# Gathers issued one item earlier, the shared weights' rest on VectorE, a reordered routing stage and plain accumulating transfers

## What was changed

In the expert stage, from item 4 on, the gather of item m + 4 is issued before GpSimd waits for the output of item m, not behind the add of item m. The 16 shared tiles, whose rows stand one after another in the output, are added by plain transfers that accumulate, not by indirect ones. In the routing stage the rest of the shared weights is computed by VectorE. The output projection runs two groups ahead instead of one and alternates between two PSUM banks of its own; the normalization is cut in two, so that the next group's residual add and statistics stand ahead of the picking of experts, and the square root ahead of the exponential.

```diff
...
-                def split_shared(q):
-                    for n, (rows, cols) in enumerate(PIECES_OF_W):
-                        pool.wait_ge(sh_hi, q * len(PIECES_OF_W) + n + 1)
-                        nc.gpsimd.tensor_tensor(sh_parts[q][1][0:rows, cols], wbuf[0][0:rows, cols],
-                                                sh_parts[q][0][0:rows, cols].bitcast(F32), ALU.subtract)\
-                            .then_inc(sh_lo, 1)
...
-                split_shared(0)
-                scatter(0)
-                split_shared(1)
-                for it in range(1, NGRP - 1):
+                for it in range(NGRP - 1):
                     scatter(it)
...
                 for m in range(NI):
+                    if m >= FIRST:
+                        gather(pool, m + XB)
                     wait_alone(pool, d_out, m + 1)
                     if m:
                         wait_alone(pool, added, m * 16)
 
-                    pool.indirect_dma_start(
+                    kind, t = item(m)
+                    if kind == "shared":
+                        pool.dma_start(out_rows[:, t, :], dsc[m % AB], accum_op=ALU.add).then_inc(added, 16)
+                    else:
+                      pool.indirect_dma_start(
                         out=out, out_offset=bass.IndirectOffsetOnAxis(ap=slot_tok[:, column(m):column(m) + 1], axis=0),
                         in_=dsc[m % AB], in_offset=None, compute_op=ALU.add,
                         bounds_check=T - 1, oob_is_err=False).then_inc(added, 16)
-                    if m + XB == FIRST:
-                        pool.wait_ge(tok_ready, 2)
-                    gather(pool, m + XB)
+                    if m < FIRST:
+                        if m == 0:
+                            pool.wait_ge(tok_ready, 2)
+                        gather(pool, m + XB)
...
-                    for n, j in enumerate(OUT_ORDER):
-                        if it:
-                            pe.wait_ge(y_out, (it - 1) * KD + n + 1)
-                        if j == 1:
-                            wait_for(pe, r_sub, it - 1)
-                        elif j == 0:
-                            wait_for(pe, pos_read, it - 1)
+                    for j in range(KD):
+                        wait_for(pe, y_out, it * KD + j - 1)
                         for k in range(KD):
-                            last = nc.tensor.matmul(psum[:, j, :], woT[:, k, j * P:(j + 1) * P],
+                            last = nc.tensor.matmul(psum[:, 2 + j % 2, :], woT[:, k, j * P:(j + 1) * P],
                                                     oT[:, it % 2 * KD + k, :], start=(k == 0), stop=(k == KD - 1))
                         last.then_inc(y_mm, 1)
...
-                    if it:
-                        pe.wait_ge(h2t_out, it * KD)
+                    wait_for(pe, h2t_out, it * KD)
...
                 def turn_h(it):
-                    pe.wait_ge(x1_done, it * GT + GT)
                     for t in range(GT):
                         pe.wait_ge(h2_ready, it * GT + t + 1)
...
-                    if it + 1 < NGRP:
-                        pe.wait_ge(y_out, (it + 1) * KD + 3)
+                    wait_for(pe, r_sub, it)
...
-                    if it + 1 < NGRP:
-                        pe.wait_ge(y_out, (it + 1) * KD + 4)
+                    wait_for(pe, pos_read, it)
...
                 output_projection(0)
                 turn_y(0)
+                output_projection(1)
                 for it in range(NGRP):
-                    output_projection(it + 1)
                     turn_h(it)
+                    turn_y(it + 1)
                     logits(it)
-                    turn_y(it + 1)
+                    output_projection(it + 2)
                     positions(it)
...
-                    for n, j in enumerate(OUT_ORDER):
-                        act.wait_ge(y_mm, it * KD + n + 1)
-                        nc.scalar.activation(yT[:, j, :], psum[:, j, :], ACT.Identity, bias=boga[:, j, b:b + 1],
+                    for j in range(KD):
+                        act.wait_ge(y_mm, it * KD + j + 1)
+                        nc.scalar.activation(yT[:, j, :], psum[:, 2 + j % 2, :], ACT.Identity, bias=boga[:, j, b:b + 1],
                                              scale=modT[:, GA, j, b:b + 1]).then_inc(y_out, 1)
+
+                def deviation(it):
+                    if it >= NGRP:
+                        return
+                    act.wait_ge(l2_var, it + 1)
+                    nc.scalar.activation(std3, var3, ACT.Sqrt).then_inc(l2_std, 1)
 
                 act.wait_ge(bg_ready, 1)
                 keep_y(0)
+                deviation(0)
+                keep_y(1)
+                round_shared(0)
                 for it in range(NGRP):
-                    if it < HALVES:
-                        round_shared(it)
-                    act.wait_ge(l2_var, it + 1)
-                    nc.scalar.activation(std3, var3, ACT.Sqrt).then_inc(l2_std, 1)
-                    keep_y(it + 1)
                     act.wait_ge(h2t_mm, it + 1)
                     if it:
                         act.wait_ge(lg_mm, it)
                     for k in range(KD):
                         nc.scalar.copy(h2T[:, k, :], psum[:, T_BANKS + k, :]).then_inc(h2t_out, 1)
+                    deviation(it + 1)
                     act.wait_ge(r_sub, it + 1)
                     nc.scalar.activation(lexp[:, :, :], lsub, ACT.Exp).then_inc(r_exp, 1)
+                    keep_y(it + 2)
+                    if it + 1 < HALVES:
+                        round_shared(it + 1)
...
-                def normalize(it):
+                def rest_of_shared(q):
+                    for n, (rows, cols) in enumerate(PIECES_OF_W):
+                        dve.wait_ge(sh_hi, q * len(PIECES_OF_W) + n + 1)
+                        nc.vector.tensor_tensor(sh_parts[q][1][0:rows, cols], wbuf[0][0:rows, cols],
+                                                sh_parts[q][0][0:rows, cols].bitcast(F32), ALU.subtract)\
+                            .then_inc(sh_lo, 1)
+
+                def add_and_measure(it):
                     if it >= NGRP:
                         return
-                    b = it // HB
                     x_of = [xs[:, it % 2 * GT + t, :] for t in range(GT)]
                     dve.wait_ge(x3_in[it % 2], (it // 2 + 1) * 16)
...
                     dve.wait_ge(l2_v, it * N2 + 2 * GT)
                     nc.vector.tensor_scalar(var3, mv3[:, :, 1], EPS, None, ALU.add).then_inc(l2_var, 1)
+
+                def normalize(it):
+                    if it >= NGRP:
+                        return
+                    b = it // HB
+                    x_of = [xs[:, it % 2 * GT + t, :] for t in range(GT)]
                     dve.wait_ge(l2_std, it + 1)
...
                 nc.vector.tensor_copy(slot_tok[:, E:NI], tile_tok[:, :]).then_inc(tok_ready, 1)
+                add_and_measure(0)
                 normalize(0)
+                rest_of_shared(0)
                 for it in range(NGRP):
+                    add_and_measure(it + 1)
                     pick(it)
                     normalize(it + 1)
                     place(it)
+                    if it + 1 < HALVES:
+                        rest_of_shared(it + 1)
...
```

More of the change, by code:

```diff
@@ L884, in build @@
         dest = sb("dest", [P, GT, TOPK], scope=scope)
-        OUT_ORDER = (2, 3, 1, 0)
         T_BANKS = 4
```

## What the kernel has to compute

```python
x = x + ga * attention(h)                # ends with out @ w_out.T + b_out
h = _layernorm(x) * (1 + cb) + sb
logits = h @ gate_w.T                    # 64 experts
topk_w, topk_idx = top_k(softmax(logits), 6)
# position of each (token, k) within its expert; valid if position < CAP = 128
buf[eid, pos] = h[token]                 # 64 x 128 rows of 512
g = silu(buf @ w_gate); u = buf @ w_up   # F = 352
d = (g * u) @ w_down
y[token] += topk_w * d                   # over a token's 6 experts
gs = silu(h @ sh_gate.T); us = h @ sh_up.T     # 704 = two halves of 352
y = y + gs * us @ sh_down.T
x = x + gb * y
```

## Where the time went without the edit

| | |
|---|---|
| time, median of 3 | 1741.62 us |
| the profiled execution's own time | 1742.04 us |
| its span | 1740.3 us |
| TensorE (PE) busy | 1428.6 us, 82% |
| VectorE (DVE) busy | 839.7 us, 48% |
| ScalarE (ACT) busy | 602.1 us, 35% |
| GpSimd (POOL) busy | 398.7 us, 23% |
| chain that ended last: PE / DMA / DVE / POOL | 32% / 14% / 9% / 4% |
| granted TensorE clock, mean | 0.907 of full speed |

### Its profile

How to read it: one execution, slowest core, us unless ns; L and a number is a source line. 1 busy time by engine, 2 the same in 40 slices (tenths; PEclk the granted TensorE clock), 3 DMA queues, 4 the chain that set the end, 5 groups by cost and what they waited for, 6 DMA issues and landing times.

```text
span 1740.3 us, 25422 instructions
## 1 busy us (share of the span) xinstructions
PE 1428.6 (82%) x8884; PEld 998.0 (57%) x8884; DVE 839.7 (48%) x1663; ACT 602.1 (35%) x1315; POOL 398.7 (23%) x338
## 2 busy tenths in 40 slices
PE   6699989989999977552986878787797879787897
PEld 3256656656566634342964665566574647564666
DVE  5256646656656726763243343344443434343442
ACT  3155646646656722120122222121222222222221
POOL 0011010110110020757522222223222222122221
PEclk9899999999999987765998999899998989898999
DMA  7541332422422065043166676766766676667742
GB/s 266 134 98 56 74 86 57 98 64 80 98 62 62 2 234 193 10 140 124 27 186 213 197 234 207 223 197 206 245 198 208 190 242 203 222 189 219 242 105 37
DMA packets 83432, 257.88 MB, mean 148 GB/s; under 512 B 14176, under 2 KB 14560, under 8 KB 73952
## 3 DMA queue, kind: packets, MB, share of 16 engines
q1 hardware_dynamic: 61840, 212.77, 36.8%
q0 software_dynamic: 21456, 43.35, 12.8%
HBM read 186.99 MB, written 33.98 MB: 127 GB/s over the span
## 4 chain that ended last, share of the span: by engine, by line
PE 32%; DMA 14%; DVE 9%; issue 4%; POOL 4%; ACT 1%; POOLq 0%; DVEq 0%; ACTq 0%; SPq 0%
DMA xe<-h_dram,slot_tok 13%; PE psum L1198 13%; PE psum L1238 8%; PE psum L1203 6%; POOL out L1092 3%; PE psum L1187 2%; PE psum L1115 1%; DVE arena L1501 1%; POOL slot_dram L1069 1%; PE psum L1149 1%; ACT guT_hi L1319 1%; DVE x_mod L1374 1%; DVE arena L1506 1%; DVE arena L1378 1%; PE psum L1217 1%
## 5 line engine op out<-in xcount | busy, mean ns | idle before, releaser
L1198 PE MATMUL psum<-wbuf,arena 128*128 128x352 f32 x1024 | 362.6, 502 | 0.0
L1092 POOL DMA_INDIRECT out<-arena,slot_tok x80 | 134.6, 1683 | 635.7 <-DVE arena L1506 371.8
L1198 PEld LDWEIGHTS psum<-wbuf,arena 128*128 128x128 f32 x1024 | 211.3, 212 | 104.5 <-issue 30.0
L751 DVE TENSOR_REDUCE arena<-psum 128x1 f32<-128x128 f32 (+7 forms) x256 | 192.1, 753 | 151.4 <-PE psum L639 148.8
L712 ACT ACTIVATE arena<-psum,arena 128x128 f32<-128x128 f32 (+7 forms) x256 | 190.0, 743 | 113.7 <-DVE arena L751 110.1
L1327 ACT ACTIVATE arena<-psum 128x352 f32<-128x352 f32 x96 | 44.6, 465 | 500.1 <-PE psum L1198 347.6
L1187 PE MATMUL psum<-ident,xe 128*128 128x128 f32 x320 | 61.0, 323 | 177.9 <-DMA xe<-h_dram,slot_tok 177.9
L1479 DVE TENSOR_TENSOR guT_lo<-psum,guT_hi 128x256 fp32r<-128x256 f32 x192 | 59.3, 351 | 296.7 <-ACT guT_hi L1319 296.7
L622 PE MATMUL psum<-hT,wg 128*128 128x512 f32 x384 | 187.1, 616 | 9.6 <-PEq L181 7.7
L649 PE MATMUL psum<-ident,arena 128*128 128x128 f32 x1152 | 174.3, 277 | 2.5 <-ACT arena L529 1.9
L637 PE MATMUL psum<-ks,qs 128*128 128x512 f32 (+3 forms) x384 | 151.8, 454 | 16.1 <-issue 7.1
(11 more groups left out here) (155 smaller groups left out, 2306.8 us busy)
## 6 DMA issues: line engine op xcount, KB each, us to landing
wbuf<-wgu SPq DMA_DIRECT2D x64, 1408.0 KB, 6.5
wbuf<-wd SPq DMA_DIRECT2D x64, 512.0 KB, 7.0
qs<-arena SPq DMA_DIRECT2D x124, 128.0 KB, 2.4
ks<-arena SPq DMA_DIRECT2D x124, 128.0 KB, 2.4
wbuf<-wd SPq DMA_DIRECT2D x64, 192.0 KB, 8.0
arena<-wmod SPq DMA_DIRECT2D x6, 1024.0 KB, 12.6
xs<-x SPq DMA_DIRECT2D x2, 2048.0 KB, 14.1
oT_dram<-arena SPq DMA_DIRECT2D x8, 512.0 KB, 2.9
```

The lines of the kernel that those rows point to most:

```text
L751: nc.vector.tensor_reduce(low[:, i % 2, h:h + 1], s_bank(n)[:, 0:(i + 1) * P], AX_X, ALU.min)\
L1092: pool.indirect_dma_start(out=out, out_offset=bass.IndirectOffsetOnAxis(ap=slot_tok[:, column(m):column(m) + 1], axis=0), in_=dsc[m % AB], ...
L1198: last = nc.tensor.matmul(psum[:, 2 + up, 0:F], xeT[m % 2][:, k, :], gu_of(wbuf[e % WB])[:, k, cols], start=(k == 0), stop=(k == KD - 1))
```

## Expected

TensorE, short of gathered rows, was taken to bound the expert stage, and GpSimd's scatters to time the first gather. Savings of 80 + 10 + 25 = 115 us off 1741.6 gave 1627 us, between 1575 and 1690.

## Measured

The edit saved 11.9% of the run time.

The changed kernel takes 1534.87 us, the median of four runs (1530.60 to 1538.38), beside 1742.57 us for the kernel before; the ratio is 0.8807, 95% interval 0.8778 to 0.8837. That is 208 us less, against 115 forecast, and outside the range given.

The account below looks back on a forecast made before the run.

Parts of the forecast that it names:

- The step that failed: Expert stage: adds settle at 9 to 10 us per routed item and become the limit; about 80 of 156 us saved.
- The fear behind that step: Expert stage: GpSimd's add chain replaces the gather as the limit, so only half of the 156 us is counted.
- The second term: Expert stage: TensorE idles less and so runs less at its lower clock, some 10 us saved.
- The routing stage: Before the first gather: subtraction moved to VectorE and VectorE's waits shortened, about 25 of 27 us saved.
- The 35 us of work: Routing stage: VectorE, given the subtraction, has some 35 us of work against a scatter train of about 31.
- Plain adds for the shared tiles: Expert stage: plain adds for 16 shared tiles save nothing of size.
- The rival: Expert stage: gathers and weight loads crowd adds, 2 us more per routed add, 128 us; about 1845 us; slower: 0.03.

## Review

### Why the prediction was wrong

The main cause of the gain is the gathers' lead, that is, how many items ahead of its use a gather leaves. With the gathers alone moved in front of the adds, one item more of lead, the kernel took 1564.4 us, 175 of the 208 us. The prediction had that mechanism and its place right; it was wrong by size, in two of its three terms. It added up 80 us of waits, 10 us of clock and 25 us of the routing stage; the traces show 132.5, 47.8 and 26.2 us.

- The step that failed: the prediction said that adds would settle at 9 to 10 us for a routed item and that GpSimd's chain of adds would then be the limit, so that only half of the 156 us of gather waits would go, about 80 us. In the changed kernel 132.5 us of them went (156.6 to 24.1). The 9 to 10 us came from one pair of the kernel before, 10.16 us apart. That pair was typical of adds held by the transfer before them (median 10.2 us), but only 18 of 80 adds were held there, and the first of the pair landed 9.3 us after its issue, where the median was 4.9. After the change 45 of 80 are held, an add lands later (7.5 us median), and yet from one routed add to the next add it is 8.55 us on average, and 8.17 us with six buffers for gathered rows, where TensorE never waits for a gather inside the stage. TensorE's own pace, with the shared items counted in (two units of work each), is 703.1 / 80 = 8.8 us for an item, and adds 8.55 us apart just keep it, where adds 9 to 10 us apart would not have. Why the held adds follow one another faster than before the change, no run here shows.
- The fear behind that step was not empty: the chain of adds stands right behind the limit. With a short write put in front of each routed add and waited for, 4.2 us on average, the changed kernel took 1693.4 us, 158 us more, and six buffers gave back only 17 of them. The 24.1 us of waits that are left hang on the adds too: with the routed rows written and not added, 4.1 us are left. Whether it becomes the limit hangs on less than a microsecond of its spacing, and one pair does not give that.
- The second term: the prediction gave the clock 10 us, without working it out. The same 3264 matmuls took 750.9 us before and 703.1 us after, 47.8 us less, at a mean granted clock of 0.91 and 0.99: behind a stall TensorE runs its next matmuls at the lower of its two clock levels (eight took 3.99 us behind a stall of 7.06 us, and 2.53 us later on). Putting the gathers' old lead back, with three buffers, brought 125 us of waits and 40 us of busy time back together: about a third of a microsecond for each microsecond of stall. Even with its own count of 80 us of waits the clock would have been worth 25 to 30 us at that rate, not 10.
- The routing stage was forecast at 25 us and gave 24 alone (1714.5 us) and 26.2 us in the trace of the changed kernel (first row turned at 794.5, not 820.7 us). The 35 us of work that the prediction gave VectorE for a group stood in none of its rows; in the changed kernel VectorE finished its second group 34.5 us behind the first, with one half of the shared weights' rest between them, and the third 30.1 us behind the second. The way to the gain was partly another: the prediction priced the subtraction of the shared weights on GpSimd by the 9.63 us that it kept GpSimd. The move to VectorE alone saved 9.7 us, but while the second and third trains of scatters still waited 5.36 and 10.95 us for VectorE. What it ended was a hold-up of VectorE itself, a small add of 0.23 us that took 9.18 us while GpSimd subtracted. That the two prices agree is luck. The new order brings the rest, by taking those waits away.
- Plain adds for the shared tiles were called nothing of size. Without them the changed kernel took 1542.3 us against 1535 to 1538, 5 to 7 us more and not clear of the intervals.
- The rival, early gathers that crowd the adds' transfers until the kernel is slower, did not happen: adds and gathers did land later (median 4.9 to 7.5 us and 4.5 to 7.0 us), at a DMA share that rose from 0.70 to 0.88 in the middle of the stage, but this can have cost TensorE little more than the 24.1 us of waits that are left and the slower matmuls behind them.

That the lead is the cause and not the order of add and gather on the queue is shown from both sides. With the gathers in front of the adds but the old lead (three buffers) the kernel took 1703.8 us. With the gathers behind the adds but the new lead (five buffers, nothing else changed) it took 1557.8 us, against 1564.4 for the gathers moved in front alone.

### What to carry to other kernels

When a prefetch is issued behind the end of an older item, count its lead in items of work and compare it with the transfer's landing time in a crowded stretch; one item more, by a buffer or by moving the issue in front of a wait, can take out nearly the whole wait, and here six buffers, some 30 us faster than the change itself, took out the rest. Price a stall of TensorE by more than its length: here each microsecond waited cost about a third of a microsecond more in slower matmuls behind it. And before a second chain is called the next limit, compare its spacing with the mean pace of the first over all its items, here 8.55 us between adds with 8.8 us of TensorE's work on an item. A spacing read where a chain is seldom the limit need not carry over: the few held adds of the kernel before stood 10.2 us apart.

### What was unexpected of the hardware

A small VectorE instruction can stand still for as long as GpSimd computes: the add of two 128x64 tiles took 9.18 us while GpSimd's subtraction ran, and 0.23 us otherwise. With the subtraction back on GpSimd in the changed kernel's order, the same befell another operation (that kernel's timeline):

```profile
721.78 9.66 POOL L1060 TENSOR_TENSOR sh_lo<-wbuf,sh_hi 128x2816 fp32r<-128x2816 f32 x3
722.28 0.69 DVE L1373 BATCH_NORM_STATS2 arena<-xs 128x6 f32<-128x512 f32 x1
722.89 0.67 DVE L1371 TENSOR_TENSOR xs<-xs,psum 128x512 f32<-128x512 f32 x1
...
726.25 5.23 DVE L1378 TENSOR_SCALAR arena<-arena 128x4 f32<-128x4 f32 x1
```

The statistics and the add with one operand in PSUM ran beside the subtraction at 0.69 and 0.67 us; an operation on four elements of each partition, with its input and output in SBUF, took 0.17 us elsewhere and stood for 5.23 us here, until the subtraction ended (726.25 + 5.23 = 731.48; 721.78 + 9.66 = 731.44). The Trainium skill, "SBUF — State Buffer", section "Who interferes with whom", says that VectorE and GpSimd share one pair of ports under an exclusive lock, which a VectorE instruction with two SBUF inputs needs against a GpSimd instruction that reads SBUF, and which a tensor_scalar may take in its two-port mode. The 9.18 us agree with it, and so do the two that were not held, each with at most one input in SBUF; the 5.23 us agree if the operation took that mode, which no run here shows.

The subtraction is three instructions of GpSimd in a row, and a held operation need not wait for the last. In the kernel before, during the subtraction for the other half of the weights, one came through behind the first of the three (641.79 + 6.15 = 647.94; 646.25 + 1.72 = 647.97):

```profile
641.79 6.15 POOL L1061 TENSOR_TENSOR sh_lo<-wbuf,sh_hi 128x2816 fp32r<-128x2816 f32 x1 [118.61 <-ACT sh_hi L1269]
...
646.25 1.72 DVE L1366 TENSOR_SCALAR arena<-arena 128x4 f32<-128x4 f32 x1
```
